# Up weights between parts of own x, own tiles on two engines, row statistics and SiLU table moved forward

## The chip, the cores and the metric

One Trainium2 chip; the same program runs on its 8 NeuronCores (four on each of two dies) with different data. The metric is the device time of the slowest core in microseconds, median of several executions.

## The reference, cut to what matters

```python
xn = layernorm(x)                       # x: 8 x 1024 x 256
y  = x + attn(xn) + ffn(xn)
# attn: S = sigmoid(log_decay) * S + k v^T, o = q S, RMS norm of o, o @ o_w.T
# ffn:  logits = xn @ w_gate.T, softmax, two experts of eight chosen through groups;
#       shared = silu(xn @ sw1.T) * (xn @ sw3.T) @ sw2.T
#       each chosen expert's row is added to row flat_idx of the output
```

`flat_idx` holds expert numbers (0 to 7), so the routed part adds only to the first eight rows; it needs the routing of all 8192 tokens.

## The kernel before, in words

Each core owns one sequence of 1024 tokens, in eight tiles of 128 tokens (`own`), loaded in four parts of two tiles each (`OWN_PARTS` 4, `OT` 2). It normalises them to `xn`, transposes them to `xnt`, and computes attention (`e_sb` by a scan along time on VectorE, L486) and the shared feed-forward part (`up_part`, L845) for them. It also routes all 8192 tokens: the other 7168 come transposed in seven pieces of 1 MB (`xt`, L261), TensorE forms their logits and sums from `xt` (`route_x`) and from the squares that ScalarE makes of it (`squares`, L351; `route_squares`). The routing is done in two batches, each of four "halves" of 1024 tokens: logits gathered in one PSUM bank, copied by ScalarE (`copy_logits`, L362), transposed by TensorE (L895), and then a long chain of small VectorE instructions (L556 to L698), broken by an Exp on ScalarE (`router_exp`, L367). Then come the output products (L902), the expert part for the core's row (L1010 to L1102) and the stores.

Nothing is planned by a program: each engine has one queue written out by hand, and semaphores order the engines.

- SyncE (L257 to L263) issues the four own parts, the up weights `wup`, the seven pieces and two more weights. ScalarE's queue issues `par`, `ident`, `row` and `cst` (L332 to L335).
- VectorE (L701 to L760): `qk` from the small parameters, `layer_norm(0)`, the decay `lam` (L708, L709), `layer_norm(1)` to `(3)`, `normalize(2)` (two tiles, L717), the gate's mean `top` and `wgx` (L723, L725), `normalize(3)`, the row's statistics (L729 to L734), `c_col` from `p_qk` (L736), four small operations, `scan(0)`, `scan(1)`, `e_squares` (L519), the row's state, `gate_mul(0, 0)`, and the first batch's routing.
- GpSimd (L305 to L311): for each part the power -0.5 (`rstd`, L300) and `shift` (L303); then a memset of `ws`; then the same for the row.
- ScalarE (L369 to L396): Exp for the decay; part 0 and part 1 normalised, two tiles each (L374); `copy_x(0)`, `copy_x(1)` (L343, PSUM to `xnt`); `squares(1)`; the row's normalisation `row_n` (L380); `silu(0, 0)` (L356), in front of which the SiLU table is loaded; `squares(2)`, `squares(3)`, `silu(0, 1)`, `copy_logits(0)`.
- TensorE (L927 to L968): products of ones that keep it busy (`keep_clock`, L925), the gate mean, six more, `transposes(0)`, `transposes(1)`, three more, then up products and `transposes(2)`, `(3)` in turn, the product `p_qk` (L948), `route_own` (L866), `route_x(1)`, `route_squares(1)`, `up_part(0, 1, 0)`, the row's transposes, routing of halves 2 and 3 with `route_mean_squares` (L874) between, which waits for `e_squares`.

The counts behind two waits: each VectorE instruction wrapped in `done` adds one to `setup`, and VectorE waits for it before it goes on.

```python
transposes(0)
transposes(1)
keep_clock(3)
...
up_part(0, 0, 0, [0])
transposes(2)
pe.wait_ge(xnt_ready, 2)
up_part(0, 0, 0, [1])
transposes(3)
pe.wait_ge(setup, 6)
up_part(0, 0, 1)
```

Of the kernel before, what the change touches and what calls it, by code (L numbers as in the profile page):

```python
# [4 lines left out]
P = 128  # L5
# [37 lines left out]
S_Q, S_K, S_NW, S_LD, S_EB, S_WG = 0, 2, 4, 6, 8, 16  # L43
S_END = S_WG + KC * EO
OWN_TILES = NT * TT


def build(nc, x_t, x_own, x_row, small, w_up, w_down, w_o, w1, w2, w3, identity, consts, out_own, out_row):
# [13 lines left out]
    with ctx:  # L62
# [191 lines left out]
        @block.sync  # L254
        def _(sp):

            for i in range(OWN_PARTS):  # L257
                sp.dma_start(own[:, OT * i:OT * i + OT, :], x_ov[i]).then_inc(own_in[i], 16)
            sp.dma_start(wup[:, :, :], w_up.rearrange("p (k n) -> p k n", k=KC)).then_inc(up_in, 16)
            for i, (at, n) in enumerate(PIECES):  # L260
                sp.dma_start(xt[:, :, at:at + n], piece(at)).then_inc(xt_in[i], 16)  # L261
            sp.dma_start(wdn[:, :, :], w_down.rearrange("p (k n) -> p k n", k=KC)).then_inc(down_in, 16)
            sp.dma_start(wo[:, :, :], w_o.rearrange("p (k n) -> p k n", k=KC)).then_inc(o_in, 16)  # L263

            sp.wait_ge(xt_in[-1], 16)
            sp.wait_ge(x_routed, 3)
            sp.wait_ge(sq_ready, 3)
            for k in range(KC):
                sp.dma_start(w1_sb[:, k, :, :], w1[k].rearrange("p (g h) -> p g h", g=E)).then_inc(w1_in, 16)
            for k in range(KC):  # L270
                sp.dma_start(w3_sb[:, k, :, :], w3[k].rearrange("p (g h) -> p g h", g=E)).then_inc(w3_in, 16)
            sp.wait_ge(sq_routed, 5)
            sp.dma_start(w2_sb, w2.rearrange("h (g d) -> h g d", g=E)).then_inc(w2_in, 16)
            for i in range(OWN_PARTS):
                sp.wait_ge(y_ready, max(i, 1))
                sp.dma_start(out_v[i], own[:, OT * i:OT * i + OT, :]).then_inc(stored, 16)
            sp.wait_ge(row_done, 1)
            sp.dma_start(out_row, row_y[0:P:SLOT, :]).then_inc(stored, 16)
            sp.wait_ge(stored, 16 * (OWN_PARTS + 1))

        @block.gpsimd
        def _(pool):
# [19 lines left out]
                pool.wait_ge(rstd_step, i + 1)  # L302
                G.tensor_tensor(shift[:, at], neg_mean[:, at], rstd[:, at], ALU.mult).then_inc(ln_ready, 1)  # L303

            for i in range(OWN_PARTS):  # L305
                token_scale(i)
            G.memset(ws[:, :, 3 * E:SLOT], 0.0).then_inc(zeros_set, 1)
            pool.wait_ge(row_step, 4)
            G.tensor_tensor(row_rstd[:, :], row_var[:, :], power[0:E, :], ALU.pow).then_inc(row_step, 1)
            pool.wait_ge(row_step, 5)  # L310
            G.tensor_tensor(row_shift[:, :], row_neg[:, :], row_rstd[:, :], ALU.mult).then_inc(row_step, 1)  # L311
            pool.wait_ge(ms_read, 1)
            G.tensor_tensor(rms[:, :], rms[:, :], power[:, :].to_broadcast([P, OWN_TILES]), ALU.pow).then_inc(rms_ready, 1)
            pool.wait_ge(row_silu, 2)
# [16 lines left out]
        def _(act):  # L331
# [8 lines left out]
            def copy_x(i):  # L340
                for k in range(KC):
                    act.wait_ge(tp_ready, 2 * i + k + 1)
                    A.activation(xnt[:, i, k, :], tp[i][k], ACT.Copy).then_inc(xnt_ready, 1)  # L343
# [24 lines left out]

            act.wait_ge(small_in, 16)  # L369
            A.activation(lam[:, :], par[:, S_LD:S_LD + KC], ACT.Exp, scale=-1.0).then_inc(decay_exp, 1)  # L370
            for i in range(OWN_PARTS // 2):
                act.wait_ge(ln_ready, i + 1)
                for t in range(OT * i, OT * i + OT):
                    A.activation(xn[:, t, :], own[:, t, :], ACT.Identity, bias=shift[:, t:t + 1],  # L374
                                 scale=rstd[:, t:t + 1]).then_inc(xn_ready[i], 1)
            copy_x(0)
            copy_x(1)
            squares(1)
            act.wait_ge(row_step, 6)
            A.activation(row_n[:, :], row[:, :], ACT.Identity, bias=row_shift[:, :], scale=row_rstd[:, :])\  # L380
                .then_inc(row_norm, 1)
            silu(0, 0)
            squares(2)
            squares(3)
            silu(0, 1)
            copy_logits(0)
# [70 lines left out]
        def _(dve):  # L457
# [243 lines left out]
            V.memset(ones[:, :], 1.0).then_inc(ones_set, 1)  # L701
            V.memset(avg[:, :], 1.0 / DIM).then_inc(ones_set, 1)
            V.memset(ones_b[:, :], 1.0).then_inc(ones_set, 1)  # L703
            dve.wait_ge(small_in, 16)
            done(V.tensor_tensor(qk[:, :], par[:, S_Q:S_Q + KC], par[:, S_K:S_K + KC], ALU.mult))
            layer_norm(0)
            dve.wait_ge(decay_exp, 1)
            done(V.tensor_scalar(lam[:, :], lam[:, :], 1.0, None, ALU.add))  # L708
            done(V.reciprocal(lam[:, :], lam[:, :]))  # L709
            layer_norm(1)  # L710
            layer_norm(2)
            layer_norm(3)

            def normalize(i):
                dve.wait_ge(ln_ready, i + 1)
                for t in range(OT * i, OT * i + OT):
                    V.tensor_scalar(xn[:, t, :], own[:, t, :], rstd[:, t:t + 1], shift[:, t:t + 1], ALU.mult, ALU.add)\  # L717
                        .then_inc(xn_ready[i], 1)

            normalize(2)  # L720
            dve.wait_ge(zeros_set, 4)
            dve.wait_ge(gate_mean, 1)
            done(V.tensor_copy(top[:, 0:EO], p_wg))  # L723
            for k in range(KC):
                done(V.tensor_tensor(wgx_blocks[:, k, :, 0:EO], wg[:, k, :].unsqueeze(1).to_broadcast([P, SLOTS, EO]),  # L725
                                     top[:, 0:EO].unsqueeze(1).to_broadcast([P, SLOTS, EO]), ALU.subtract))
            normalize(3)
            dve.wait_ge(row_in, 16)
            V.bn_stats(row_stats[:, :], row[:, :]).then_inc(row_step, 1)  # L729
            dve.wait_ge(row_step, 1)  # L730
# [1 line left out]
            dve.wait_ge(row_step, 2)  # L732
            V.tensor_scalar(row_var[:, :], row_mv[:, 1:2], LN_EPS, None, ALU.add).then_inc(row_step, 1)
            V.tensor_scalar(row_neg[:, :], row_mv[:, 0:1], -1.0, None, ALU.mult).then_inc(row_step, 1)  # L734
            dve.wait_ge(qk_sum, 1)
            done(V.tensor_copy(c_col[:, :], p_qk))  # L736
            done(V.tensor_copy(own_one_b[:, :], own_one))
            V.tensor_tensor(c_sq[:, :], c_col[:, :], c_col[:, :], ALU.mult).then_inc(params, 1)
            V.tensor_tensor(o_scale[:, :], c_col[:, :], par[:, S_NW:S_NW + KC], ALU.mult).then_inc(params, 1)
# [90 lines left out]
        def _(pe):  # L830
# [91 lines left out]
            def keep_clock(n):  # L922

                for _ in range(n):
                    T.matmul(bank[6][:, 0:P], ones[:, :], ones[:, :], start=True, stop=True)  # L925
# [4 lines left out]
            for k in range(KC):  # L930
                last = T.matmul(p_wg, avg[:, :], wg[:, k, :], start=(k == 0), stop=(k == KC - 1))
            last.then_inc(gate_mean, 1)
            keep_clock(6)
            pe.wait_ge(ident_in, 16)
            transposes(0)
            transposes(1)
            keep_clock(3)
            pe.wait_ge(up_in, 16)
            pe.wait_ge(xnt_ready, 1)
            up_part(0, 0, 0, [0])  # L940
            transposes(2)
            pe.wait_ge(xnt_ready, 2)
            up_part(0, 0, 0, [1])
            transposes(3)
            pe.wait_ge(setup, 6)
            up_part(0, 0, 1)
            pe.wait_ge(cst_in, 16)
            T.matmul(p_qk, heads, qk[:, :], start=True, stop=True).then_inc(qk_sum, 1)  # L948
            pe.wait_ge(xnt_ready, 4)
            route_own(range(4), True)  # L950
            route_x(1)
            route_squares(1)
            pe.wait_ge(setup, 7)
            up_part(0, 1, 0)
            pe.wait_ge(row_norm, 1)
            for k in range(KC):
                last = T.transpose(p_row[:, k * E:k * E + E], row_n[:, k * P:(k + 1) * P], ident[0:E, 0:E])
# [234 lines left out]
```

## Time and profile before

| | us |
|---|---|
| median of 3 executions | 82.11 (81.91 to 82.20) |
| the profiled execution | 82.7 |
| its span on the slowest core (core 3) | 80.9 |
| spans of the eight cores | 79.7 to 80.9 |

The span runs from a core's first to its last instruction; the time of an execution also holds the little around it (82.7 against 80.9). Busy time in that span: TensorE 74.1 us (92%), VectorE 58.0 (72%), ScalarE 46.3 (57%), GpSimd 9.8 (12%). In rows, PE is TensorE's matmuls, PEld its weight loads, DVE VectorE, ACT ScalarE, POOL GpSimd, SPq and ACTq the queues that issue transfers. A row with "x4" merges four instructions of one line.

### The profile page before, as it was taken

How to read it: one execution, taken by the hardware profiler on the slowest of the kernel's cores; microseconds unless marked ns; L12 is line 12 of the kernel's file. 1: busy time of each engine (PE TensorE's matmuls, PEld its weight loads, DVE VectorE, ACT ScalarE, POOL GpSimd, SP SyncE). 2: the span in 40 equal slices, each digit the busy share in tenths (PEclk: the TensorE clock that was granted, in tenths of full speed). 3: DMA queues.
4: the chain of work that ended last, by engine and by line, in shares of the span. 5: the costliest groups of instructions: out<-in, count | busy, mean ns of one | idle time of the engine just before them, and what ended most of it. 6: DMA issues, size and time to landing. Idle time of an engine off the chain costs nothing.

```text
span 80.9 us, 1891 instructions; the slowest of 8 cores (79.7 to 80.9 us)
## 1 busy us (share of the span) xinstructions
PE 74.1 (92%) x742; PEld 48.3 (60%) x742; DVE 58.0 (72%) x197; ACT 46.3 (57%) x66; POOL 9.8 (12%) x30
## 2 busy tenths in 40 slices
PE   3999679999998999999999997999899999999770
PEld 3999474564444543544453885468687876655660
DVE  2066987079998198999999899999890177499710
ACT  0343470899970899992193897426525942858000
POOL 6004673100000000700000200001500000000000
PEclk9999999999999999999999999999999999999999
DMA  0899999999999999729999810000000000003730
GB/s 0 240 151 229 321 308 312 362 338 324 330 334 314 294 354 302 260 58 326 225 290 298 314 73 0 0 0 0 0 12 0 0 0 0 0 0 127 266 142 1
DMA packets 4681, 13.96 MB, mean 173 GB/s; under 512 B 568, under 2 KB 832, under 8 KB 4544
## 3 DMA queue, kind: packets, MB, share of 16 engines
q1 hardware_dynamic: 4216, 13.63, 53.2%
q10 hardware_dynamic: 456, 0.21, 1.2%
q8 instruction: 6, 0.10, 0.6%
q14 instruction: 3, 0.02, 0.1%
HBM read 12.79 MB, written 1.05 MB: 171 GB/s over the span
## 4 chain that ended last, share of the span: by engine, by line
DVE 40%; PE 36%; DMA 7%; ACT 5%; issue 4%; POOL 3%; SPq 0%; POOLq 0%; DVEq 0%
PE pair L902 12%; DMA own<-x_own 7%; DVE e_sb L486 6%; PE pair L845 6%; PE pair L1066 4%; DVE xt L519 3%; DVE own L499 2%; PE pair L1010 2%; PE pair L1052 2%; DVE own L496 2%; PE pair L1033 2%; PE pair L836 2%; DVE newton_t L574 2%; ACT L404 2%; PE pair L925 2%
## 5 line engine op out<-in xcount | busy, mean ns | idle before, releaser
L845 PE MATMUL pair<-xnt,wup 128*128 128x512 f32 x32 | 16.0, 611 | 0.0
L454 ACT ACTIVATE xt<-pair 128x1024 f32<-128x1024 f32 x8 | 8.1, 1024 | 5.0 <-PE pair L1066 5.0
L925 PE MATMUL pair<-ones 128*128 128x128 f32 x54 | 9.6, 344 | 1.3 <-DVE ones_b L703 1.3
L925 PEld LDWEIGHTS pair<-ones 128*128 128x128 f32 x54 | 8.8, 253 | 1.5 <-DVE ones_b L703 1.3
L902 PE MATMUL pair<-wo,e_sb 128*128 128x256 f32 x32 | 7.9, 386 | 0.4 <-ACT xt L411 0.4
L845 PEld LDWEIGHTS pair<-xnt,wup 128*128 128x128 f32 x32 | 5.3, 189 | 5.0 <-issue 4.9
L902 PE MATMUL pair<-wdn,xn 128*128 128x256 f32 x32 | 8.0, 389 | 0.0
L351 ACT ACTIVATE sq_b<-xt 128x2048 f32<-128x2048 f32 x4 | 7.4, 1902 | 0.0
L857 PE MATMUL pair<-xt,wgx 128*32 128x256 f32 x112 | 7.4, 382 | 0.0
L902 PEld LDWEIGHTS pair<-wo,e_sb 128*128 128x128 f32 x32 | 5.8, 190 | 1.7 <-ACT xt L411 0.8
L902 PEld LDWEIGHTS pair<-wdn,xn 128*128 128x128 f32 x32 | 5.8, 190 | 1.7 <-issue 0.8
L798 DVE CAST ws_tr_sb<-pair 128x512 fp32r<-128x512 f32 x3 | 2.1, 692 | 5.6 <-PE pair L1052 5.6
L351 ACT ACTIVATE sq<-xt 128x2048 f32<-128x2048 f32 x3 | 5.6, 1905 | 0.0
L1066 PE MATMUL pair<-a_blk,ws_tr_sb 128*128 128x512 f32 x16 | 5.6, 442 | 0.0
L857 PEld LDWEIGHTS pair<-xt,wgx 128*32 128x32 f32 x112 | 3.3, 109 | 3.4 <-issue 1.5
L1077 PE MATMUL pair<-xt,ws 128*32 128x128 f32 x128 | 4.9, 278 | 0.1
L362 ACT ACTIVATE l_sb<-pair 128x512 f32<-128x512 f32 x2 | 1.2, 597 | 5.9 <-PE pair L857 5.9
L1077 PEld LDWEIGHTS pair<-xt,ws 128*32 128x32 f32 x128 | 3.1, 109 | 2.2 <-ACT xt L454 1.3
L857 PE MATMUL pair<-sq_b,wsq 128*32 128x256 f32 x64 | 4.2, 381 | 0.0
L374 ACT ACTIVATE xn<-own,shift,rstd 128x256 f32<-128x256 f32 x4 | 2.2, 593 | 3.5 <-POOL shift L303 3.5
L411 ACT ACTIVATE xt<-pair,rms 128x256 f32<-128x256 f32 x6 | 2.5, 470 | 2.2 <-PE pair L902 2.2
L343 ACT ACTIVATE xnt<-pair 128x512 f32<-128x512 f32 x4 | 2.2, 594 | 2.8 <-PE pair L836 2.8
(179 smaller groups left out, 128.1 us busy)
## 6 DMA issues: line engine op xcount, KB each, us to landing
xt<-x_t SPq DMA_DIRECT2D x7, 1024.0 KB, 17.6
xt<-w SPq DMA_DIRECT2D x4, 512.0 KB, 7.6
own<-x_own SPq DMA_DIRECT2D x4, 256.0 KB, 6.0
sq<-w SPq DMA_DIRECT2D x1, 1024.0 KB, 12.5
out_own<-own SPq DMA_DIRECT2D x4, 256.0 KB
wup<-w_up SPq DMA_DIRECT2D x1, 512.0 KB, 8.1
wdn<-w_down SPq DMA_DIRECT2D x1, 256.0 KB, 21.4
wo<-w_o SPq DMA_DIRECT2D x1, 256.0 KB, 19.0
```

The source lines that it names most:

```text
L343: A.activation(xnt[:, i, k, :], tp[i][k], ACT.Copy).then_inc(xnt_ready, 1)
L351: A.activation(sq_of[a][:, :, h * HALF:h * HALF + HALF], xt[:, :, HALF * j:HALF * j + HALF], ACT.Square).then_inc(sq_ready, 1)
L411: A.activation(o_part_sb[:, n, :], o_bank[:, t * DIM:(t + 1) * DIM], ACT.Copy, scale=rms[:, at:at + 1])\
L454: A.activation(s_rows[:, n % ROW_BUFS, :], z[n % 2][:, :], ACT.Silu).then_inc(row_act_ready, 1)
L486: V.tensor_tensor_scan(e_sb[:, k, TILE * i:TILE * i + TILE], lam[:, k:k + 1].to_broadcast([P, TILE]), xnt[:, i, k, :], start, ALU.mult, AL ...
L519: V.scalar_tensor_tensor(e_sq[:, k, :], e_sb[:, k, :], c_sq[:, k:k + 1], e_sb[:, k, :], ALU.mult, ALU.mult).then_inc(esq_ready, 1)
L845: last = T.matmul(up[i][2 * m + n], wup[:, k, cols], xnt[:, i, k, :], start=(k == 0), stop=(k == KC - 1))
L857: last = T.matmul(to[:, halves, :], w[:, SLOT * slot:SLOT * slot + SLOT], groups[:, c, halves, :], start=(start and j == 0), stop=(stop an ...
L902: last = T.matmul(bank_of[:, t * DIM:(t + 1) * DIM], rows_of(t, k), w[:, k, :], start=(k == 0), stop=(k == KC - 1))
L925: T.matmul(bank[6][:, 0:P], ones[:, :], ones[:, :], start=True, stop=True)
L1066: last = T.matmul(z[n % 2][:, j * TILE:(j + 1) * TILE], ws_t[q][:, at * P:(at + 1) * P], a_blk[:, :, :].rearrange("p t h -> p (t h)"), sta ...
L1077: last = T.matmul(p_acc[SLOT * c:SLOT * c + SLOT, :], ws[:, 8 * n + j, :], s_rows[:, n % ROW_BUFS, j * HID:(j + 1) * HID], start=(n == 0 a ...
```

## The change

The up weights' transfer is issued between own parts 1 and 2. Both engines normalise own tiles: of parts 0, 1 and 3 ScalarE makes the first tile and VectorE the second; part 2 is ScalarE's alone. VectorE subtracts the mean and multiplies (no `shift`, so it waits for `rstd` only). VectorE's queue is reordered: parts 0 and 1 first, then `qk` and the decay, then the row's statistics, then `layer_norm(2)`, `top`, `layer_norm(3)`, `wgx`. GpSimd makes the row's power before parts 2 and 3, and the memset of `ws` after them. ScalarE loads the SiLU table by a SiLU of one column right after the decay's Exp, makes `copy_x(0)` and `row_n` before part 2, and all own work before the squares. TensorE issues one up product fewer ahead of each of the later transposes, moves `p_qk` and `up_part(0, 1, 0)` forward, and has 3 products of ones fewer (6 become 2, and one is new).

```diff
+QK_SETUP, TOP_SETUP, C_SETUP = 1, 4, 7
@@ SyncE
             for i in range(OWN_PARTS):
+                if i == 2:
+                    sp.dma_start(wup[:, :, :], w_up.rearrange("p (k n) -> p k n", k=KC)).then_inc(up_in, 16)
                 sp.dma_start(own[:, OT * i:OT * i + OT, :], x_ov[i]).then_inc(own_in[i], 16)
-            sp.dma_start(wup[:, :, :], w_up.rearrange("p (k n) -> p k n", k=KC)).then_inc(up_in, 16)
@@ GpSimd
-            for i in range(OWN_PARTS):
-                token_scale(i)
-            G.memset(ws[:, :, 3 * E:SLOT], 0.0).then_inc(zeros_set, 1)
+            token_scale(0)
+            token_scale(1)
             pool.wait_ge(row_step, 4)
...
+            token_scale(2)
+            token_scale(3)
+            G.memset(ws[:, :, 3 * E:SLOT], 0.0).then_inc(zeros_set, 1)
@@ ScalarE
             A.activation(lam[:, :], par[:, S_LD:S_LD + KC], ACT.Exp, scale=-1.0).then_inc(decay_exp, 1)
-            for i in range(OWN_PARTS // 2):
+            act.wait_ge(power_set, 1)
+            A.activation(silu_first[:, :], power[:, :], ACT.Silu)
+            def normalize(i, tiles):
                 act.wait_ge(ln_ready, i + 1)
...
+            normalize(0, [0])
+            normalize(1, [0])
             copy_x(0)
-            copy_x(1)
-            squares(1)
             act.wait_ge(row_step, 6)
             A.activation(row_n[:, :], row[:, :], ACT.Identity, bias=row_shift[:, :], scale=row_rstd[:, :])\
                 .then_inc(row_norm, 1)
+            normalize(2, range(OT))
+            normalize(3, [0])
+            copy_x(1)
+            squares(1)
+            squares(2)
             silu(0, 0)
-            squares(2)
             squares(3)
@@ VectorE
+            def normalize(i, tiles):
+                dve.wait_ge(rstd_step, i + 1)
+                for t in tiles:
+                    n = OT * i + t
+                    V.tensor_scalar(xn[:, n, :], own[:, n, :], mean_var[:, n, 0:1], rstd[:, n:n + 1],
+                                    ALU.subtract, ALU.mult).then_inc(xn_ready[i], 1)
+            layer_norm(0)
+            layer_norm(1)
+            normalize(0, [1])
             dve.wait_ge(small_in, 16)
             done(V.tensor_tensor(qk[:, :], ...))
-            layer_norm(0)
+            normalize(1, [1])
             (decay)
-            layer_norm(1)
-            layer_norm(2)
-            layer_norm(3)
-            normalize(2); top; wgx; normalize(3)
             (row statistics)
+            layer_norm(2)
+            (top)
+            layer_norm(3)
+            (wgx)
+            normalize(3, [1])
             dve.wait_ge(qk_sum, 1)
             done(V.tensor_copy(c_col[:, :], p_qk))
+            dve.wait_ge(cst_in, 16)
@@ TensorE
-            keep_clock(6)
+            keep_clock(2)
             pe.wait_ge(ident_in, 16)
             transposes(0)
+            keep_clock(1)
             transposes(1)
             keep_clock(3)
             pe.wait_ge(up_in, 16)
             pe.wait_ge(xnt_ready, 1)
             up_part(0, 0, 0, [0])
-            transposes(2)
             pe.wait_ge(xnt_ready, 2)
             up_part(0, 0, 0, [1])
+            pe.wait_ge(cst_in, 16)
+            pe.wait_ge(setup, QK_SETUP)
+            T.matmul(p_qk, heads, qk[:, :], start=True, stop=True).then_inc(qk_sum, 1)
+            pe.wait_ge(setup, TOP_SETUP)
+            up_part(0, 0, 1, [0])
+            transposes(2)
+            up_part(0, 0, 1, [1])
             transposes(3)
-            pe.wait_ge(setup, 6)
-            up_part(0, 0, 1)
-            pe.wait_ge(cst_in, 16)
-            T.matmul(p_qk, heads, qk[:, :], start=True, stop=True).then_inc(qk_sum, 1)
+            pe.wait_ge(setup, C_SETUP)
+            up_part(0, 1, 0)
             pe.wait_ge(xnt_ready, 4)
             route_own(range(4), True)
             route_x(1)
             route_squares(1)
-            pe.wait_ge(setup, 7)
-            up_part(0, 1, 0)
```

## Rows read from the trace of the kernel before

**Rows 1.** The cores: span and mean granted TensorE clock of each.
```profile
core 3: 80.9 us, clock 1.000
core 7: 79.7 us, clock 1.000
```
**Rows 2.** The chain that ended last, core 3: start, us, what (pieces kept).
```profile
1.17 5.84 DMA own<-x_own
...
17.19 2.26 DVE e_sb L486 x2
...
28.05 0.20 DVE newton_t L556
```
**Rows 3.** The timeline, core 3, VectorE: start, us, line, operation, what ended idle time.
```profile
7.11 0.75 DVE L471 BATCH_NORM_STATS2 stats<-own 128x6 f32<-128x256 f32 x2 [0.65 <-DMA own<-x_own]
...
8.32 0.75 DVE L471 BATCH_NORM_STATS2 stats<-own 128x6 f32<-128x256 f32 x2
...
12.15 0.81 DVE L717 TENSOR_SCALAR xn<-own,rstd,shift 128x256 f32<-128x256 f32 x2
12.88 0.41 DVE L729 BATCH_NORM_STATS2 row_stats<-row 8x6 f32<-8x256 f32 x1
...
16.56 0.16 DVE L736 COPY c_col<-pair 128x2 f32<-128x2 f32 x1 [2.83 <-PE pair L948]
```
**Rows 4.** The same timeline, GpSimd and ScalarE in the first 11 us.
```profile
8.50 0.70 POOL L300 TENSOR_TENSOR rstd<-var_eps,power 128x2 f32<-128x2 f32 x1 [1.25 <-DVE neg_mean L477]
...
9.50 1.09 ACT L374 ACTIVATE xn<-own,shift,rstd 128x256 f32<-128x256 f32 x2 [1.12 <-POOL shift L303]
```
**Rows 5.** The same timeline, ScalarE from 14.5 us.
```profile
14.51 1.08 ACT L343 ACTIVATE xnt<-pair 128x512 f32<-128x512 f32 x2 [2.31 <-PE pair L836]
...
17.88 1.28 ACT L356 ACT_TABLE_LOAD   x1
...
19.67 3.70 ACT L351 ACTIVATE sq_b<-xt 128x2048 f32<-128x2048 f32 x2
...
32.50 3.71 ACT L351 ACTIVATE sq_b<-xt 128x2048 f32<-128x2048 f32 x2
```
**Rows 6.** The same timeline, TensorE's matmuls.
```profile
10.64 0.66 PE L836 MATMUL pair<-ident,xn 128*128 128x128 f32 x4 [1.32 <-ACT xn L374]
...
14.53 1.88 PE L845 MATMUL pair<-xnt,wup 128*128 128x512 f32 x4
...
16.25 0.28 PE L948 MATMUL pair<-qk,cst 128*128 128x2 f32 x2
...
24.58 1.07 PE L874 MATMUL pair<-xt,wsq 128*32 128x256 f32 x16 [0.47 <-DVE xt L519]
```
**Rows 7.** Transfers into own, core 3: issues, us from issue to landing.
```profile
L258 SPq DMA_DIRECT2D own<-x_own x4: 383/420/429, 0.7 to 2.1; - x4
...
DMA to landing us min/median/max: 3.7/6.0/7.5
```
**Rows 8.** The transfer into wup, core 3: issue, us to landing.
```profile
L259 SPq DMA_DIRECT2D wup<-w_up x1: 429/429/429, 2.6 to 2.6; - x1
...
DMA to landing us min/median/max: 8.1/8.1/8.1
```
**Rows 9.** The fifth of the seven pieces of x, core 3: issue, us to landing.
```profile
L261 SPq DMA_DIRECT2D xt<-x_t x1: 817/817/817, 6.9 to 6.9; - x1
...
DMA to landing us min/median/max: 20.0/20.0/20.0
```
**Rows 10.** TensorE's products of ones, core 3: all, then the twelve after the gate mean.
```profile
1.32 5.78 PE L925 MATMUL pair<-ones 128*128 128x128 f32 x28 [1.32 <-DVE ones_b L703]
...
7.30 1.58 PE L925 MATMUL pair<-ones 128*128 128x128 f32 x12
```
**Rows 11.** Products of ones of core 0 from 5 to 6.5 us: ns min/median/max.
```profile
L925 PE MATMUL pair<-ones x9: 421/421/421, 4.7 to 6.4; 128*128 128x128 f32 x9
```
**Rows 12.** The waits of core 5 up to 30 us: longest for own tiles.
```profile
PE pair L836 <- ACT xn L374: 1.5, 1, 1.5
```

More of the change, by code:

```diff
@@ L370, in _ @@
             A.activation(lam[:, :], par[:, S_LD:S_LD + KC], ACT.Exp, scale=-1.0).then_inc(decay_exp, 1)
-            for i in range(OWN_PARTS // 2):
+            act.wait_ge(power_set, 1)
+            A.activation(silu_first[:, :], power[:, :], ACT.Silu)
+            def normalize(i, tiles):
                 act.wait_ge(ln_ready, i + 1)
-                for t in range(OT * i, OT * i + OT):
-                    A.activation(xn[:, t, :], own[:, t, :], ACT.Identity, bias=shift[:, t:t + 1],
-                                 scale=rstd[:, t:t + 1]).then_inc(xn_ready[i], 1)
+                for t in tiles:
+                    n = OT * i + t
+                    A.activation(xn[:, n, :], own[:, n, :], ACT.Identity, bias=shift[:, n:n + 1],
+                                 scale=rstd[:, n:n + 1]).then_inc(xn_ready[i], 1)
+            normalize(0, [0])
+            normalize(1, [0])
             copy_x(0)
-            copy_x(1)
-            squares(1)
             act.wait_ge(row_step, 6)
@@ L703, in _ @@
             V.memset(ones_b[:, :], 1.0).then_inc(ones_set, 1)
+            def normalize(i, tiles):
+                dve.wait_ge(rstd_step, i + 1)
+                for t in tiles:
+                    n = OT * i + t
+                    V.tensor_scalar(xn[:, n, :], own[:, n, :], mean_var[:, n, 0:1], rstd[:, n:n + 1],
[3 more added lines that the diff above has]
+            normalize(0, [1])
             dve.wait_ge(small_in, 16)
             done(V.tensor_tensor(qk[:, :], par[:, S_Q:S_Q + KC], par[:, S_K:S_K + KC], ALU.mult))
-            layer_norm(0)
+            normalize(1, [1])
             dve.wait_ge(decay_exp, 1)
@@ L709, in _ @@
             done(V.reciprocal(lam[:, :], lam[:, :]))
-            layer_norm(1)
-            layer_norm(2)
-            layer_norm(3)
[L714 to L727, printed above, removed]
             dve.wait_ge(row_in, 16)
@@ L734, in _ @@
             V.tensor_scalar(row_neg[:, :], row_mv[:, 0:1], -1.0, None, ALU.mult).then_inc(row_step, 1)
+            layer_norm(2)
+            dve.wait_ge(zeros_set, 4)
+            dve.wait_ge(gate_mean, 1)
+            done(V.tensor_copy(top[:, 0:EO], p_wg))
+            layer_norm(3)
+            for k in range(KC):
+                done(V.tensor_tensor(wgx_blocks[:, k, :, 0:EO], wg[:, k, :].unsqueeze(1).to_broadcast([P, SLOTS, EO]),
+                                     top[:, 0:EO].unsqueeze(1).to_broadcast([P, SLOTS, EO]), ALU.subtract))
+            normalize(3, [1])
             dve.wait_ge(qk_sum, 1)
             done(V.tensor_copy(c_col[:, :], p_qk))
+            dve.wait_ge(cst_in, 16)
             done(V.tensor_copy(own_one_b[:, :], own_one))
```

## The prediction

> **What bounds the kernel now.** I read the cores first, then the chain of waits, then the timeline of each engine up to 35 us, then the transfers' landings. The cores differ by 1.2 us and every one shows the full granted clock [rows 1]; the time is that of the slowest, core 3, so I work on core 3. Its chain [rows 2] is to be read for what it does before 28 us: part 1 of own x lands at 7.0, its normalisation and transposes follow, TensorE's queue leads to `p_qk`, then VectorE runs scan(0), scan(1) and e_squares back to back from 17.2 to 24.5, TensorE's mean squares wait for them (0.47 us idle at 24.58 [rows 6]), and from 28.05 the routing chain holds VectorE for 18 us. VectorE sat idle for 2.83 us in front of `c_col` [rows 3]: it had done its own work by 13.7 and waited for `p_qk`, which stands in TensorE's queue behind six up products and `transposes(3)`. TensorE itself has almost no idle time between 10.64 and 24.1. So two engines stand close behind each other: VectorE's idle can be taken out, but TensorE must then deliver earlier too.
>
> **The change part by part, on core 3.**
>
> The transfers. Own parts land at 4.4 for the first and 9.6 for the last [rows 7]; with part 1 at 7.0 [rows 2]. wup lands at 2.6 + 8.1 = 10.7 [rows 8]. The five together are 1.5 MB, and reordering them moves no byte: whoever stands at 1 MB lands at about 9.6 and whoever is last at about 10.7. So after: wup 9.6, part 2 between them at about 10.15 (estimate), part 3 at 10.7 instead of 9.6. The bounds for part 2 are 9.6 and 10.7. wup's own earlier landing is worth 0: its first user starts after `xnt`, over 11 us. The seven pieces stand behind the same bytes as before, so they land as before; the fifth at 6.9 + 20.0 = 26.9 [rows 9].
>
> VectorE. From 7.11 (part 1 has landed, unchanged) I add durations: a layer_norm is 1.2 (from the start of one part's statistics at 7.11 to the next one's at 8.32 [rows 3]), so part 1 ends at 8.4. One tile of xn costs 0.4 (half of 0.81 [rows 3]), to 8.75; `qk` 0.16 with its own wait, to 8.9. `rstd` of part 1 is ready at 9.2 [rows 4], so its tile takes 9.25 to 9.65. Decay two instructions, 0.35, to 10.0. The row's statistics 0.85 (from 12.88 to 13.73, where the idle time of 2.83 before `c_col` begins [rows 3]), to 10.85. layer_norm(2) 1.2, to 12.05; part 2 landed at 10.15, 0.7 us of cover. `top` 0.18, layer_norm(3) 1.2, to 13.45, with part 3 landed 1.5 us before it is wanted. The two wgx instructions 0.4, to 13.85. GpSimd's power for part 3 is 13.55 to 14.35 (0.7 to 0.8 [rows 4]); the last tile ends at 14.8. `c_col` and what follows took 0.6 before scan(0) (16.56 [rows 3] to 17.19 [rows 2]), so **scan(0) starts at 15.4 instead of 17.2**: 1.8 us. VectorE does three tiles where it did four; that saves 0.4 of this. Both scans and e_squares then end at 22.75 instead of 24.5 if `xnt` of the second half is there for scan(1), at 17.65.
>
> GpSimd. The row's power (0.55) and shift (0.2) run 10.9 to 11.75, before part 2's numbers exist at 12.1: cost 0. The memset of `ws` (0.5) moves behind part 3, where GpSimd has nothing until 32 us: 0.
>
> ScalarE. One tile of part 1 takes 0.59 instead of 1.09 for two [rows 4]: transposes(1) can start at 10.1 instead of 10.64, **0.5 us**. The new SiLU and its table load, 1.28 [rows 5] plus 0.2, run from 4.9 to 6.4, and the first tile can't start before `shift` of part 0 at 6.9: cost 0 (with that cover gone, up to 1.5 us; bound 0 to 0.1). copy_x(0) ends at 11.7, row_n (256 columns like a tile, 0.6) takes 11.8 to 12.4; part 2's two tiles start at `shift`, 12.2 + 0.7 + 0.25 = 13.2, and end at 14.3. One tile of part 3 ends at 15.2. copy_x(1), 1.08, follows transposes(3) at 16.0 and ends at 17.1, in time for scan(1) by half a microsecond and 1.5 us later than before. Then, with no table load in between: squares(1) 17.1 to 19.0, squares(2) to 20.9, silu 0.6, squares(3) to 23.4 (1.85 each, half of 3.70 [rows 5]). squares(3) thus ends when it did before (19.67 + 3.70 = 23.37): the 1.28 us of the moved table pays for the later start.
>
> TensorE. After transposes(1) at 10.1: ones products, two up products and `p_qk` to 13.2, one half up product pair to 14.1. transposes(2) wait for ScalarE until 14.35, a new wait of 0.25 with all of TensorE's queue behind it. One group to 15.65, transposes(3) to 16.1 (their tiles are ready at 15.25), up_part(0,1,0) 1.75 (as in 14.53 to 16.25 [rows 6]), then 0.9 for each group of 16 narrow products (1.07 less the overlap with the next [rows 6]): route_own to 18.75, route_x(1) to 19.6, route_squares(1) to 20.5 (squares(1) at 19.0), row transposes 0.2, route_x and route_squares(2) to 22.5 (squares(2) at 20.9), route_x(3) to 23.4. e_squares is there at 22.75, so the wait of 0.47 us before the mean squares is gone and **they start at 23.4 instead of 24.58: 1.15 us**. squares(3) at 23.4 is wanted at 24.3, 0.9 us of cover. So what is late next is TensorE itself: VectorE's 1.8 is worth 1.15 here, and its idle time before the first batch grows to about 2.6.
>
> What the 1.15 meets later. copy_logits(0), transposes, and VectorE's chain come 1.1 earlier. squares(5) can begin with the fifth piece at 26.9 and would start at 27.8, 0.9 us of cover; the Exp behind it then follows at 31.1 instead of 32.15. Of the second batch, squares(6) and (7) took 32.50 to 36.2 [rows 5] and the last piece holds squares(7) at about 34.3, so it gains only 0.1, but TensorE wants it at 37.9 after the change. From there VectorE's chain and TensorE's output products shift as one. **Sum: 0.5 (transposes(1)) + 0.47 (mean squares' wait) + 0.4 (three products of ones at 0.13 [rows 10]) - 0.25 (new wait), about 1.1 us.**
>
> The three fewer products of ones leave TensorE idle from about 7.7 to 8.8 and again 9.5 to 10.1. Before, core 3 had 1.32 us of idle in front of transposes(1) [rows 6] and core 5 had 1.5 [rows 12], and the transposes behind ran at the fast duration. The value I take for this is 0; the bound on the bad side is in the rivals. "TensorE: Matmul & The Clock Gate" of the Trainium skill (the part on the HAM clock gate) says that the throttled state is the default and activity releases it, which speaks against taking products of ones away; by that rule the sum could come out as in the clock rival below.
>
> The profiled execution took 82.7, 0.6 above the median of 82.11. Its span falls from 80.9 to 79.8, its time to 81.6; against the median that is 82.1 - 1.1 = **81.0 us**.
>
> **The rivals.**
> - *More of VectorE's 1.8 comes through.* For it: TensorE's durations that I added are rounded up, and core 3 had the latest part 1 but for a few tenths. Against: squares(5) can't begin before 26.9 and squares(3) has only 0.9 of cover, so about 2.0 is the ceiling. 80.1 to 80.5. Chance 0.08.
> - *Part 2, or the row, arrives late.* wup's 512 KB stand in front of part 2, and layer_norm(2) has only 0.7 us of cover; everything of VectorE, and transposes(2) on TensorE, is queued behind. The row's landing isn't shown; before it was used at 12.88, now at 10.0. Each microsecond past 10.8 costs one; the gain is gone at 11.9. Against it: all five transfers were in by 10.7 before. Or ScalarE's squares(3) run past 24.3, with the same effect. 81.6 to 82.3. Chance 0.18.
> - *TensorE falls to its lower level (1.2 GHz) near 9 us.* The 28 early products took 5.78 us, 0.206 each, those after 7.3 us 0.132 [rows 10]; on core 0 they were still at 421 ns at 6.4 [rows 11], 5 us after TensorE began. Five microseconds at 0.64 of the speed lose 1.8 us on a TensorE queue that has no slack any more, and one core is enough. It decides as soon as more than 1.1 is lost, about 3 us at the lower level. 81.0 + 1.8 = 82.8, slower. For it: fewer products, two gaps close together. Against it: gaps of this size passed before. Chance 0.14.
> - *The forecast*, a gain of 0.6 to 1.6: chance 0.60.
>
> **How the numbers follow.** About 0.3% (0.25 us) is what a measurement of this kernel can tell from no change. Faster takes the forecast, the larger gain and a third of the late-arrival case: 0.60 + 0.08 + 0.06 = 0.74. Same takes most of the rest of that case and the clock's smallest losses, 0.13; slower 0.13. The range leaves out the clock rival at its full price and a gain over 2.0: 80.1 to 82.3. The forecast's own range is 80.5 to 81.5.
>
> **What would show it.** Right: scan(0) at about 15.4 and mean squares at 23.4 with no wait for L519; DVE's idle in front of the first routing instruction near 2.6 us; no table load at 17.9 but one at 4.9; squares(3) ending at 23.4 as before; the L556 instruction at about 26.9. Wrong: a DVE wait for own x over 10.8 us, `xnt` late for scan(1), transposes at over 400 ns, an Exp still at 32.1, or a wait that opens after 28 us and gives the microsecond back.

## The result and the profile after

| | us |
|---|---|
| before, median of 5 | 82.15 (81.91 to 83.76) |
| after, median of 5 | 81.30 (81.09 to 81.54) |
| ratio after to before | 0.9903, 95% interval 0.9874 to 0.9931 |
| profiled execution after | 81.2, span 79.4 on the slowest core (3) |
| spans of the eight cores | 78.7 to 79.4 |

The ratio makes it 0.8 us faster (0.0097 of 82.15; interval 0.6 to 1.0). The two profiled executions differ by more, 1.5 us, because that of before was one of its slower ones (82.7 against a median of 82.15). The ratio leaves out executions more than 1.5% above the fastest of their kernel, here the one of 83.76.

The timeline of the changed kernel, core 3, VectorE up to the scans (start, duration, what ended idle time):

```profile
3.39 0.75 DVE L484 BATCH_NORM_STATS2 stats<-own 128x6 f32<-128x256 f32 x2 [2.12 <-DMA own<-x_own]
...
4.61 0.74 DVE L484 BATCH_NORM_STATS2 stats<-own 128x6 f32<-128x256 f32 x2
...
10.44 0.75 DVE L484 BATCH_NORM_STATS2 stats<-own 128x6 f32<-128x256 f32 x2 [1.96 <-DMA own<-x_own]
...
14.73 0.14 DVE L750 COPY c_col<-pair 128x2 f32<-128x2 f32 x1
...
15.26 2.33 DVE L499 TENSOR_TENSOR_SCAN e_sb<-lam,xnt 128x512 f32<-128x512 f32 x2
...
26.57 0.19 DVE L569 COPY newton_t<-pair 128x32 f32<-128x32 f32 x1 [2.43 <-PE pair L910]
```

The idle time of 2.83 us in front of `c_col` [rows 3] is gone, scan(0) starts at 15.26 instead of 17.19 [rows 2], and the first routing instruction at 26.57 instead of 28.05. New is the wait of 1.96 us in front of layer_norm(2): part 2 of own x, behind the up weights, lands at 10.4. Part 1 was used at 4.61, where before it landed at 7.0, so the two profiles of core 3 aren't alike at their start; a pair that is alike stands with the third timing below.

The same timeline, TensorE:

```profile
8.81 0.60 PE L851 MATMUL pair<-ident,xn 128*128 128x128 f32 x4
...
9.97 1.96 PE L860 MATMUL pair<-xnt,wup 128*128 128x512 f32 x4
...
13.97 0.66 PE L851 MATMUL pair<-ident,xn 128*128 128x128 f32 x4 [0.96 <-ACT xn L382]
...
23.13 1.05 PE L889 MATMUL pair<-xt,wsq 128*32 128x256 f32 x16
```

transposes(2) wait 0.96 us; from there to the mean squares (L889) TensorE has no wait, and the wait of 0.47 us there [rows 6] is gone: they start at 23.13 instead of 24.58. ScalarE, the same view:

```profile
4.89 1.28 ACT L376 ACT_TABLE_LOAD   x1
...
12.82 1.09 ACT L382 ACTIVATE xn<-own,shift,rstd 128x256 f32<-128x256 f32 x2 [2.04 <-POOL shift L305]
...
15.74 1.09 ACT L347 ACTIVATE xnt<-pair 128x512 f32<-128x512 f32 x2 [0.90 <-PE pair L851]
...
20.79 1.93 ACT L355 ACTIVATE sq_b<-xt 128x2048 f32<-128x2048 f32 x1
```

The table load of [rows 5] at 17.88 now lies at 4.89, where ScalarE has nothing else; squares(3) end at 22.7 and TensorE takes them at 24.0. And the chain that ended last, its pieces at the start:

```profile
2.09 8.32 DMA own<-x_own
...
12.82 1.10 ACT xn L382 x2
...
13.97 0.66 PE pair L851 x4
```

On this core the chain of [rows 2], through part 1 and the scans, has become one through part 2, one normalisation and TensorE's own queue.

### The profile page after: what moved, and what is told of

Its sections match the earlier page's. It is cut to its first block, busy times and chain, and to the rows that moved or that the text cites. A ratio compares the mean times of both kernels' runs of the same rounds, so it can differ in the third digit from the quotient of the medians.

```text
span 79.4 us, 1883 instructions; the slowest of 8 cores (78.7 to 79.4 us)
## 1 busy us (share of the span) xinstructions
PE 73.5 (93%) x736; PEld 47.9 (60%) x736; DVE 57.8 (73%) x196; ACT 47.1 (59%) x68; POOL 9.8 (12%) x30
## 3 DMA queue, kind: packets, MB, share of 16 engines
HBM read 12.79 MB, written 1.05 MB: 174 GB/s over the span
## 4 chain that ended last, share of the span: by engine, by line
PE 62%; DMA 10%; DVE 9%; ACT 8%; POOL 3%; issue 2%; SPq 2%; POOLq 0%; DVEq 0%
PE pair L872 16%; PE pair L860 15%; PE pair L917 12%; DMA own<-x_own 10%; PE pair L1084 4%; DVE own L512 2%; PE pair L1028 2%; PE pair L1070 2%; DVE own L509 2%; PE pair L1051 2%; ACT L417 2%; ACT L371 2%; PE pair L1095 1%; ACT xn L382 1%; PE pair L851 1%
## 5 line engine op out<-in xcount | busy, mean ns | idle before, releaser
L484 DVE BATCH_NORM_STATS2 stats<-own 128x6 f32<-128x256 f32 x8 | 3.0, 416 | 4.1 <-DMA own<-x_own 4.1
L382 ACT ACTIVATE xn<-own,shift,rstd 128x256 f32<-128x256 f32 x5 | 2.9, 594 | 2.6 <-POOL shift L305 2.6
```

The source lines that it names most:

```text
L382: A.activation(xn[:, n, :], own[:, n, :], ACT.Identity, bias=shift[:, n:n + 1], scale=rstd[:, n:n + 1]).then_inc(xn_ready[i], 1)
L484: V.bn_stats(stats[:, t, :], own[:, t, :]).then_inc(stat_step, 1)
```

## The experiments

All were timed in five rounds beside the kernel before on the same chip, in three groups of four; a ratio is that of this kernel to the one before, with its 95% interval. Where two kernels are compared, those of one group are, but for the first group (the three runs that move the up weights, and the late SiLU table): it holds no run of the changed kernel, and its ratios stand beside those of other groups. Where the times don't decide, cores of two profiles are compared by the time since VectorE began the statistics of part 1, since that start differs from core to core.

**The changed kernel twice more**, as the measure of its groups.

> The changed kernel itself, on the chip of the next three, as their measure. Ratio to the kernel before 0.985 to 0.993 (0.9903 where it was first timed).

81.60 us, 0.9919 (0.9889 to 0.9949).

> The changed kernel once more, on the chip of the next three, as their measure. Ratio to the kernel before 0.987 to 0.993.

81.25 us, 0.9880 (0.9857 to 0.9902). With the first, 0.9903, three timings give 0.7 to 1.0 us. Core 3, the slowest of this profile, had part 1 late, near the 7.11 of [rows 3]:

```profile
6.59 0.75 DVE L484 BATCH_NORM_STATS2 stats<-own 128x6 f32<-128x256 f32 x2 [1.48 <-DMA own<-x_own]
...
9.73 0.66 PE L851 MATMUL pair<-ident,xn 128*128 128x128 f32 x4 [0.52 <-ACT xn L382]
...
13.90 0.66 PE L851 MATMUL pair<-ident,xn 128*128 128x128 f32 x4
...
23.06 1.05 PE L889 MATMUL pair<-xt,wsq 128*32 128x256 f32 x16
```

From the statistics of part 1 to the mean squares core 3 took 17.47 us before (7.11 to 24.58) and takes 16.47 here: a gain of 1.0. Of it 0.39 lie in front of transposes(1) (3.53 and 3.14), 0.47 are the wait that is gone, and 0.14 are in TensorE's queue between the two (13.47 and 13.33 without the wait), for which no run shows a reason. From the mean squares to the end it is 56.3 us in both.

**The transfers' order back.**

```diff
             for i in range(OWN_PARTS):
-                if i == 2:
-                    sp.dma_start(wup[:, :, :], ...).then_inc(up_in, 16)
                 sp.dma_start(own[:, OT * i:OT * i + OT, :], x_ov[i]).then_inc(own_in[i], 16)
+            sp.dma_start(wup[:, :, :], ...).then_inc(up_in, 16)
```

> The changed kernel with the up weights issued behind all four own parts again. Theory (part 2 of own x bounds the changed kernel): part 2 lands near 7.7 instead of 10.4 on core 3, layer_norm(2) runs with no wait for it, but the first up product waits for wup at 10.7 instead of starting at 9.97; the second transposes start near 13.5 instead of 13.97: 0.2 to 0.5 us faster than the changed kernel, about 80.9. Rival (the early up weights are a source of the gain): no more than the wait for wup counts, 0.7 us slower than the changed kernel, about 82.0. Second rival (the transfers' order does nothing): 81.3.

81.18 us, 0.9852 (0.9824 to 0.9880). TensorE and VectorE of core 3:

```profile
8.91 0.73 DVE L483 BATCH_NORM_STATS2 stats<-own 128x6 f32<-128x256 f32 x2
...
10.89 1.98 PE L859 MATMUL pair<-xnt,wup 128*128 128x512 f32 x4 [1.31 <-DMA wup<-w_up]
...
13.79 0.60 PE L850 MATMUL pair<-ident,xn 128*128 128x128 f32 x4
```

layer_norm(2) starts 1.5 us earlier than in the changed kernel and with no wait, but the first up product waits 1.31 us for its weights, and transposes(2) come at 13.79 instead of 13.97. One wait has taken the place of the other. The ratio is at or below that of the changed kernel in every group, but its interval overlaps two of the three, and none of them is on record for this chip: the early up weights are no source of the gain; whether they cost 0.2 to 0.4 us isn't settled. Where part 1 is late, they do nothing: on core 2 of this run its statistics begin at 6.47 and the mean squares at 22.93, 16.46 us later, against 16.47 in the changed kernel.

**The up weights early, alone**, in the kernel before.

```diff
             for i in range(OWN_PARTS):
+                if i == 2:
+                    sp.dma_start(wup[:, :, :], ...).then_inc(up_in, 16)
                 sp.dma_start(own[:, OT * i:OT * i + OT, :], x_ov[i]).then_inc(own_in[i], 16)
-            sp.dma_start(wup[:, :, :], ...).then_inc(up_in, 16)
```

> The kernel before with only the up weights issued between own parts 1 and 2. Theory: part 2 lands at about 10.4, so layer_norm(2), (3) and normalize(2), (3), which had been done by 12.9, come 2 us later, transposes(2) near 14.4 instead of 12.8 and scan(0) about 1 to 1.5 us later: slower than before by 0.8 to 1.5 us, 83.0 to 83.6. Rival (part 1 of own x bounded the kernel before and arrives earlier once less own data stands beside it): up to 1 us faster, 81.2.

83.81 us, 1.0170 (1.0139 to 1.0200): 1.4 us slower. Core 0, the slowest:

```profile
9.68 0.75 DVE L472 BATCH_NORM_STATS2 stats<-own 128x6 f32<-128x256 f32 x2 [1.72 <-DMA own<-x_own]
...
18.20 2.33 DVE L487 TENSOR_TENSOR_SCAN e_sb<-lam,xnt 128x512 f32<-128x512 f32 x2
```

Part 2 holds layer_norm(2), and all behind it. There is more on this core: its granted clock was 0.979 over the run. Stretches of it (length, PE, PEld, DVE, ACT, POOL busy, granted clock, share of the DMA engines, GB/s):

```profile
8.00:10.00 2.00, 0.63 (x4) 0.42 (x4) 0.32 (x1) 1.49 (x4) 0.89 (x2) 1.00 0.94 268
10.00:12.00 2.00, 1.82 (x11) 1.80 (x12) 1.86 (x11) 1.22 (x3) 0.86 (x2) 0.75 0.96 319
12.00:13.00 1.00, 1.00 (x2) 0.11 (x1) 0.97 (x6) 0.00 (x0) 0.76 (x2) 0.50 1.03 324
```

After two gaps on TensorE, of 0.82 and 0.88 us, the granted clock went to 0.50, its lower level of 1.2 GHz, for about 3 us; it fell near 11.0, when TensorE had been at work again since 10.18. The other seven cores stayed at 0.999 to 1.000 and ended at 80.9 to 81.3, against 82.0. The clock isn't what makes this kernel slower: in three of its five executions no core was under 0.998, and they took 83.65 to 83.89.

**The up weights one place later**, between parts 2 and 3 (`if i == 3` for `if i == 2`).

> The changed kernel with the up weights between own parts 2 and 3. Theory: part 2 lands by about 8, wup by about 10, part 3 unchanged near 10.8, so the 1 us wait of transposes(2) is gone and TensorE runs on: 0.7 to 1.0 us faster than the changed kernel, 80.3 to 80.6. Rival (VectorE or ScalarE bound there anyway, for part 3): 81.1 to 81.3.

81.26 us, 0.9848 (0.9814 to 0.9882): 0.3 to 0.6 us better than the changed kernel's three ratios, less than expected, on another chip and with an interval that overlaps two of the three. The trace says why it isn't more. Core 3, where part 1 landed late:

```profile
6.30 0.75 DVE L484 BATCH_NORM_STATS2 stats<-own 128x6 f32<-128x256 f32 x2 [0.74 <-DMA own<-x_own]
...
10.10 0.73 DVE L484 BATCH_NORM_STATS2 stats<-own 128x6 f32<-128x256 f32 x2
```

layer_norm(2) starts 3.8 us after layer_norm(1) and waits for no transfer: between the two stand two tiles, `qk`, the decay and the row's statistics. So two things can hold it: part 2's landing, and part 1's landing plus VectorE's own 3.8 us. Moving the weights mends the first alone: here too the mean squares come 16.46 us after part 1 (6.30 to 22.76), and this core ended at 79.1. The slowest, core 1 (79.5), was held later, by the fifth piece of x in front of squares(5):

```profile
27.60 1.91 ACT L355 ACTIVATE sq<-xt 128x2048 f32<-128x2048 f32 x1 [0.66 <-DMA xt<-x_t]
```

It ended 57.0 us after the start of its mean squares, where 56.3 is the rule. So behind the two stands a third limit, on a core whose mean squares are early and whose fifth piece is late.

**The SiLU table late again.**

```diff
             A.activation(lam[:, :], par[:, S_LD:S_LD + KC], ACT.Exp, scale=-1.0).then_inc(decay_exp, 1)
-            act.wait_ge(power_set, 1)
-            A.activation(silu_first[:, :], power[:, :], ACT.Silu)
```

> The changed kernel without the early SiLU: the table is loaded in front of silu(0, 0) again. Theory: squares(3) ended at 22.72 and TensorE wanted them at 23.99, so 1.28 us later costs nearly nothing (0 to 0.15 us), 81.3 to 81.5. Rival (ScalarE's queue is on the path there): the whole 1.28 us, 82.6.

81.48 us, 0.9879 (0.9853 to 0.9906); beside the changed kernel's three ratios no difference shows. Core 1:

```profile
20.26 1.28 ACT L360 ACT_TABLE_LOAD   x1
...
21.55 0.60 ACT L360 ACTIVATE xn<-pair 128x512 f32<-128x512 f32 x1
...
24.00 1.07 PE L870 MATMUL pair<-sq_b,wsq 128*32 128x256 f32 x16
```

squares(3) end at 23.95 and TensorE takes them at 24.00, 1.05 us after the start of the mean squares, where without a wait it is 0.86 (23.13 to 23.99 in the changed kernel): it waits 0.19 us. The moved load alone is thus worth 0.2 in the changed kernel, since 1.1 of its 1.28 us are covered there. "ScalarE: Activation LUTs" of the Trainium skill (What ACT_TABLE_LOAD costs) gives 1.28 us for the load, with which the row agrees, and 1.38 us of drain on top; here the SiLU starts 0.01 us after the load's end, and the load 0.02 us after the end of squares(2), so the measurement decides: 1.28 in all.

**The row's work back behind the own parts** on three engines.

```diff
@@ VectorE: the five row instructions, from behind the decay to
             normalize(3, [1])
+            (row statistics)
             dve.wait_ge(qk_sum, 1)
@@ GpSimd: row_rstd and row_shift, from behind token_scale(1) to
             G.memset(ws[:, :, 3 * E:SLOT], 0.0).then_inc(zeros_set, 1)
+            (row_rstd, row_shift)
@@ ScalarE: row_n, from behind copy_x(0) to
             squares(1)
+            (row_n)
             squares(2)
```

> The changed kernel with the row's statistics, power and normalisation behind the own parts again on VectorE, GpSimd and ScalarE. Theory (on a core whose part 1 lands late, VectorE's own queue of 3.8 us between layer_norm(1) and layer_norm(2) is what the second transposes wait for; on the other cores part 2's landing at 10 to 10.5 is): layer_norm(2) starts up to 1.2 us earlier where part 1 is late and not at all elsewhere, while scan(0) starts 0.85 us later where part 2's landing holds it, and e_squares then bind by 0.4: within 0.3 us of the changed kernel, either way. Rival (the row's work ahead is what the gain comes from, as its GpSimd power was waited for): slower than the changed kernel by 0.8 us or more.

81.54 us, 0.9922 (0.9891 to 0.9952), against 0.9919 of the changed kernel in this group: no difference. Core 3 (79.2 us; the slowest, core 1, had 79.3):

```profile
9.82 0.75 DVE L484 BATCH_NORM_STATS2 stats<-own 128x6 f32<-128x256 f32 x2 [2.10 <-DMA own<-x_own]
...
15.42 2.33 DVE L499 TENSOR_TENSOR_SCAN e_sb<-lam,xnt 128x512 f32<-128x512 f32 x2
...
22.89 1.07 PE L889 MATMUL pair<-xt,wsq 128*32 128x256 f32 x16 [0.16 <-DVE xt L532]
```

VectorE reaches layer_norm(2) earlier but waits there for part 2, does the row's work later, and the mean squares wait for e_squares by 0.16. From the statistics of part 2 to the mean squares it is 13.07 us, where the changed kernel's core 3 had 12.69 (10.44 to 23.13): on a core that part 2 holds, this order loses 0.4.

**Both moves together**, the row behind the own parts and the weights between parts 2 and 3.

> Both: the row behind the own parts, and the up weights between own parts 2 and 3. Theory: with part 2 landed by 8 to 9, layer_norm(2) starts near 9.3 on a core with a late part 1, the second transposes near 13.1, where TensorE's own queue gets there, and the first routing instruction near 25.7 on the slowest core: 0.5 us faster than the changed kernel, 80.8. Rival (scan(0) and e_squares, which the row's work delays, bind): no faster than the changed kernel.

80.79 us, 0.9833 (0.9810 to 0.9856), 0.7 us faster than the changed kernel in the same group (0.9919) and 1.4 faster than the one before; the intervals don't overlap. Core 3:

```profile
6.01 0.75 DVE L484 BATCH_NORM_STATS2 stats<-own 128x6 f32<-128x256 f32 x2 [0.28 <-DMA own<-x_own]
...
9.03 0.75 DVE L484 BATCH_NORM_STATS2 stats<-own 128x6 f32<-128x256 f32 x2
...
9.15 0.66 PE L851 MATMUL pair<-ident,xn 128*128 128x128 f32 x4 [0.52 <-ACT xn L382]
...
13.25 0.60 PE L851 MATMUL pair<-ident,xn 128*128 128x128 f32 x4
```

layer_norm(2) follows layer_norm(1) by 3.0 us and is early enough on every core: transposes(2) wait nowhere. From transposes(1) to (2) TensorE needs 4.1 us of its own, so where part 1 is late, its landing is what is left (core 7, the slowest at 79.4, with part 1 at 6.73). It isn't so on every core: on cores 0, 2 and 6 part 3, now the last, holds layer_norm(3) by 1.0 to 1.8 us, and the mean squares wait 0.16 us for e_squares.

**TensorE's order of before** in the changed kernel.

```diff
             up_part(0, 0, 0, [0])
+            transposes(2)
             pe.wait_ge(xnt_ready, 2)
             up_part(0, 0, 0, [1])
-            (p_qk)
-            up_part(0, 0, 1, [0])
-            transposes(2)
-            up_part(0, 0, 1, [1])
             transposes(3)
-            pe.wait_ge(setup, C_SETUP)
-            up_part(0, 1, 0)
+            pe.wait_ge(setup, 6)
+            up_part(0, 0, 1)
+            (p_qk)
             pe.wait_ge(xnt_ready, 4)
             route_own(range(4), True)
             route_x(1)
             route_squares(1)
+            pe.wait_ge(setup, 7)
+            up_part(0, 1, 0)
```

> The changed kernel with TensorE's order of before from the first up product on (transposes(2) and (3) each after one product, p_qk behind four more, up_part(0, 1, 0) behind the first squares). Theory: TensorE stands idle until the tiles of part 2 are there (near 13.9), p_qk runs near 17.6, scan(0) near 18.2 instead of 15.3, later than in the kernel before, and the mean squares wait for e_squares again: 2 to 3 us slower than the changed kernel, 83.2 to 84.3. Rival (TensorE's reordering only moves work about): 81.2 to 81.7.

85.88 us, 1.0415 (1.0366 to 1.0464): 4.3 us slower than the changed kernel, beyond what was expected. Where the clock held, the expectation holds: core 3 had its mean squares at 25.68, scan(0) at 18.21, and ended at 82.0; its mean squares come 19.14 us after the statistics of part 1 (at 6.54), 2.7 later than in the changed kernel and 1.7 later than before. The rest is the clock: in each of the six executions one core or more was at 0.980 or below. Core 2, span 84.4, TensorE and then its stretches:

```profile
9.45 1.13 PE L860 MATMUL pair<-xnt,wup 128*128 128x512 f32 x2 [0.17 <-DMA wup<-w_up]
13.69 1.12 PE L851 MATMUL pair<-ident,xn 128*128 128x128 f32 x4 [3.12 <-ACT xn L382]
14.60 1.91 PE L860 MATMUL pair<-xnt,wup 128*128 128x512 f32 x2
16.30 1.06 PE L851 MATMUL pair<-ident,xn 128*128 128x128 f32 x4
```
```profile
12.00:14.00 2.00, 0.31 (x2) 0.32 (x3) 1.32 (x8) 1.14 (x3) 1.40 (x5) 0.54 0.89 274
14.00:16.00 2.00, 2.00 (x6) 1.16 (x5) 0.53 (x1) 0.56 (x1) 0.38 (x1) 0.50 1.04 340
16.00:18.00 2.00, 2.00 (x6) 1.19 (x5) 0.00 (x0) 1.03 (x3) 0.00 (x0) 0.50 1.03 336
18.00:20.00 2.00, 2.00 (x7) 0.98 (x5) 0.00 (x0) 2.00 (x3) 0.00 (x0) 0.75 0.97 334
```

TensorE stood idle for 3.12 us in front of transposes(2); the granted clock fell to 0.50 near 12.2, during this wait, and stayed there until about 19, and four transposes took 1.06 instead of 0.60. Core 7 (idle 2.27, clock 0.979) ended at 83.1. The five cores with 1.86 to 1.96 us of idle kept the clock, but so did core 1 with 2.37, so the length of this one wait doesn't tell the cores apart. "TensorE: Matmul & The Clock Gate" of the Trainium skill (the part on the HAM clock gate) has it that the slow state is the default and that activity releases it; the trace agrees: on core 2 the clock fell while TensorE stood idle, and it was back at full after 7 us, with TensorE at work since 13.69.

**TensorE's new order alone**, in the kernel before: the same lines the other way round.

> The kernel before with TensorE's new order alone (p_qk and up_part(0, 1, 0) forward, one more up product ahead of transposes(2), two in front of (3)). Theory: VectorE's idle time of 2.83 us in front of c_col goes, scan(0) starts near 14.6 as VectorE's own work ends, the wait of 0.47 us before the mean squares goes, and TensorE's queue decides: 0.4 to 0.5 us faster than before, ratio 0.994 to 0.995. Rival (the order is the whole change): 0.8 us faster, ratio 0.990. Rival (ScalarE's squares, with the table load behind row_n and copy_x(1) later, bind): no faster than before.

82.93 us, 1.0090 (1.0063 to 1.0118): 0.7 us slower than before, the last of the cases in the expectation, and beyond it. Core 0 (the slowest), in the order of time:

```profile
13.94 2.33 DVE L486 TENSOR_TENSOR_SCAN e_sb<-lam,xnt 128x512 f32<-128x512 f32 x2
...
15.87 1.09 ACT L343 ACTIVATE xnt<-pair 128x512 f32<-128x512 f32 x2 [4.25 <-PE pair L836]
...
19.25 1.28 ACT L356 ACT_TABLE_LOAD   x1
...
22.99 1.07 PE L857 MATMUL pair<-sq_b,wsq 128*32 128x256 f32 x16 [1.27 <-ACT sq_b L351]
```

VectorE's part comes out as meant, scan(0) at 13.94 and e_squares long done. But transposes(3) end later, so copy_x(1), squares(1), row_n, the table load and squares(2) stand in line on ScalarE behind 15.87, and TensorE waits 1.27 us for squares(2). ScalarE has become the bound. row_n, the table load and silu(0, 0) take 2.39 us between squares(1) and squares(2) here (18.65 to 21.04) and stand elsewhere in the changed kernel; the load's share, 1.29, is as long as the wait. Whether moving the load alone would have been enough is an estimate from these rows, which no run tests.

**Both tiles of parts 0 and 1 on ScalarE again.**

```diff
-            normalize(0, [0])
-            normalize(1, [0])
+            normalize(0, range(OT))
+            normalize(1, range(OT))
@@ VectorE
-            normalize(0, [1])
...
-            normalize(1, [1])
```

> The changed kernel with both tiles of own parts 0 and 1 made by ScalarE again (part 3 still shared). Theory: on a core whose part 1 lands late (6.4 or later) the changed kernel's TensorE runs without a wait from transposes(1) to the first routing instruction, so its one tile less on ScalarE counts whole: 0.3 to 0.5 us slower than the changed kernel, ratio to before about 0.995. Rival (part 2's landing or VectorE's queue in front of layer_norm(2), which gets 1.2 us shorter without the two tiles, decides): no slower, or up to 0.4 us faster, ratio 0.986 to 0.991.

81.37 us, 0.9906 (0.9872 to 0.9940) against 0.9880 (0.9857 to 0.9902): 0.2 us, within the intervals, so the times don't decide. The traces can be matched by part 1, whose statistics begin on core 3 at 6.53 here and at 6.59 in the changed kernel of this group, shown above:

```profile
10.07 0.66 PE L849 MATMUL pair<-ident,xn 128*128 128x128 f32 x4 [1.03 <-ACT xn L382]
...
14.16 0.60 PE L849 MATMUL pair<-ident,xn 128*128 128x128 f32 x4
```

Transposes(1) come 3.54 us after part 1 here and 3.14 there, transposes(2) 7.63 and 7.31, the mean squares 16.74 and 16.47. So the split is worth 0.4 us at transposes(1) on a core with a late part 1, of which 0.3 are left at the mean squares, and nothing where part 2's landing decides (3.53 us from its statistics to transposes(2) on core 1 here, at 10.27 and 13.80, and on the first profile's core 3).

**The products of ones back** (`keep_clock(6)` in front of transposes(0), none behind).

> The changed kernel with six products of ones in front of transposes(0) again and none between transposes(0) and (1). Theory: they end in front of the wait for part 1's tiles and cost nothing: within 0.1 us of the changed kernel. Rival (the forecast's term for three products): 0.4 us slower. A second rival (the two gaps let the clock fall now and then): faster than the changed kernel, with less spread.

81.41 us, 0.9906 (0.9873 to 0.9939). Core 2, with part 1 at 6.61:

```profile
9.75 0.66 PE L851 MATMUL pair<-ident,xn 128*128 128x128 f32 x4 [0.74 <-ACT xn L382]
...
13.93 0.66 PE L851 MATMUL pair<-ident,xn 128*128 128x128 f32 x4
```

9.75 and 13.93 beside 9.73 and 13.90 of the changed kernel, with part 1 0.02 us later: on such a core the products end inside a wait and cost nothing. The 0.2 us between the medians is within the intervals. One execution of this kernel had a core at 0.979 all the same, so the products of ones don't keep that away.

## Why the prediction was right or wrong

- **VectorE's idle time goes, and the scans start at 15.4; mean squares at 23.4 without a wait; routing at 26.9.** Measured 15.26, 23.13 and 26.57. Right in place: with TensorE's new order alone the idle time goes, and without it in the changed kernel the gain is gone. That the sizes agree on core 3 of the first profile is luck: the working had layer_norm(2) at 10.85, behind VectorE's own queue and a part 1 at 7.1; here part 1 was there by 4.61, and part 2 held layer_norm(2) to 10.44. On the core with part 1 at 6.59 the way is the one that was forecast; moved by those 0.52 us, the forecast is 14.9 and 22.9, and 15.20 and 23.06 were measured.
- **Part 1 lands at 7.0, unchanged; layer_norm(2) has 0.7 us of cover.** Wrong. Part 1's landing isn't a property of the kernel: on the cores of the runs here it came between 4.2 and 7.0. Where it is early, part 2 at 10.4 (forecast 10.15) is waited for, 1.96 us on VectorE; where it is late, VectorE's 3.8 us decide. The rival "part 2 arrives late" wanted a landing past 10.8, and in the three profiles of the changed kernel the latest was 10.7: part 2 was waited for, but not to where the gain would be lost.
- **wup's earlier landing is worth 0.** Right where part 1 is late. Where it is early, the first up product is ready at 9.97, and with the weights last it waited 1.31 us for them.
- **A new wait of 0.25 in front of transposes(2).** 0.96 on core 3, none on cores with a late part 1: there TensorE itself needs 4.17 us from transposes(1) to (2), where the working had 4.0.
- **0.4 for three products of ones.** Wrong twice. In the rows a product is two matmuls (six are the x12 of [rows 10]), so three are 0.8 us; and they stood inside the wait for part 1's tiles, as the working itself has TensorE idle up to 10.1: with the products back, transposes(1) come 3.14 us after part 1, as without them.
- **0.5 for the split of the tiles:** right in place, 0.4 in size. **0.47 for the mean squares' wait:** right.
- **The sum.** On a core with a late part 1 the gain is 1.0: 0.39, 0.47 and 0.14 in TensorE's queue that no term had. That the forecast's 1.1 is near is in part luck, since the products that brought nothing and the wait that didn't come are terms of opposite sign. The median gained 0.8 (0.7 to 1.0 in three timings). In two of the three profiles of the changed kernel part 2 held the slowest core, a limit that the sum has no term for; how much of the difference between 1.0 and 0.8 that is stays open.
- **The table load pays for ScalarE's later start, and squares(3) end at 23.4.** Right as a condition: they ended at 22.7, 1.3 us before they were wanted, and without the move 0.2 us late. The prediction called none of ScalarE's new order a gain, and none of it shows as one; but TensorE's new order alone, with ScalarE's old one, loses 0.7 us, and its trace has TensorE waiting for squares(2). What of ScalarE's order does that, the load, row_n or both tiles of part 2, wasn't taken apart.
- **Squares and last piece don't give the gain back.** Right on this core: squares(5) started without a wait, squares(7) at 33.95 were wanted at 37.5. With the weights between parts 2 and 3 the fifth piece, at 27.5, did give 0.7 back on one core.
- **The clock rival.** It did not happen in any of the changed kernel's 18 executions, whose lowest core shows 0.997. A fall does happen nearby, and its cause is open: on one core with the up weights early alone it came after two gaps of 0.8 and 0.9 us, but core 7 of the kernel with both moves together had gaps of 1.54 and 0.52 us in front of the same transposes and kept its clock, and the kernel before had a core at 0.979 in 2 of 37 executions.

## What to carry to other kernels

When three engines stand close behind one another, cost a reordering for all three queues: TensorE's new order alone made the kernel 0.7 us slower, and the changed kernel without it was slower still, by 2.7 us on a core whose clock held. Before a transfer is pulled forward, ask which one it pushes back and who waits for that: the early weights took away a wait of 1.31 us and brought one of 0.96. And a landing time read on one core is a sample; build the chain once for an early and once for a late landing.

## What the runs showed that I had not expected

- Part 1 (256 KB, second in the queue) landed between 4.2 and 7.0 us from core to core. Core 3 was the slowest in all three profiles of the changed kernel, but for two reasons: once part 1 was late (6.6), twice part 2 (10.4 and 10.7). From the mean squares to the end nearly every core takes 56.3 us, so the spread of the first profile's spans, 78.7 to 79.4, is that of its mean squares, 22.3 to 23.1.
- With TensorE's order of before in the changed kernel the granted clock fell to 0.50 on two cores, with 3.12 and 2.27 us of idle, and held on the others with 1.86 to 2.37; with the up weights early alone it fell on one core after gaps of 0.82 and 0.88 us close together. It fell during the longest wait, and after TensorE was at work again in the other two cases. A fallen clock cost core 2 of the first of these kernels 2.4 us against core 3 (84.4 and 82.0).
